# Cross-attention and mixture-of-experts kernel: the second context projection issued directly behind the first

**Trace summary.** How to read it: one execution, slowest core, us unless ns; L and a number is a source line. 1 busy time by engine, 2 the same in 40 slices (tenths; PEclk the granted TensorE clock), 3 DMA queues, 4 the chain that set the end, 5 groups by cost and what they waited for, 6 DMA issues and landing times.

```text
span 159.0 us, 3663 instructions
## 1 busy us (share of the span) xinstructions
PE 147.9 (93%) x1210; PEld 143.4 (90%) x1210; DVE 112.5 (71%) x410; ACT 101.6 (64%) x281; POOL 79.7 (50%) x141
## 2 busy tenths in 40 slices
PE   7998979569799899999999999999999999999993
PEld 7988979458699899999999989999999999999992
DVE  6358779796886888758775788568857676855381
ACT  3178677637789889648863895478739547925200
POOL 3340534218600399149513970399039717988080
PEclk9999999999999999999999999999999999999999
DMA  5799900000290074007500570039005802914802
GB/s 155 218 344 237 217 20 0 2 4 0 70 198 4 6 165 101 4 4 169 128 4 2 138 165 4 0 87 207 12 0 130 177 0 68 213 26 113 188 4 66
DMA packets 10413, 14.51 MB, mean 91 GB/s; under 512 B 1243, under 2 KB 8859, under 8 KB 9371
## 3 DMA queue, kind: packets, MB, share of 16 engines
q1 hardware_dynamic: 10107, 13.89, 37.2%
q10 hardware_dynamic: 288, 0.39, 0.9%
HBM read 13.10 MB, written 1.18 MB: 90 GB/s over the span
## 4 chain that ended last, share of the span: by engine, by line
PE 76%; ACT 9%; DVE 7%; POOL 3%; issue 3%; POOLq 0%; DVEq 0%; ACTq 0%
PE Y L931 18%; PE GU L776 9%; PE GU L778 9%; PE GU L777 9%; PE GU L782 3%; PE BQ L887 3%; PE BQ L931 3%; PE BT L827 2%; PE BK L776 2%; PE BT L828 2%; PE BQ L839 2%; PE BQ L846 2%; PE BQ L848 1%; PE BK L778 1%; PE BK L777 1%
## 5 line engine op out<-in xcount | busy, mean ns | idle before, releaser
L313 POOL TENSOR_TENSOR hid<-wbs,mul 128x256 f32<-128x256 f32 x60 | 42.7, 749 | 5.3 <-PE Y L931 4.9
L630 DVE TENSOR_TENSOR mul<-GU,sil 128x256 f32<-128x256 f32 x64 | 26.7, 421 | 16.6 <-ACT sil L416 16.1
L416 ACT ACTIVATE sil<-GU 128x256 f32<-128x256 f32 (+1 forms) x72 | 26.4, 381 | 6.2 <-PE GU L778 6.0
L931 PE MATMUL Y<-wd,hid 128*128 128x128 f32 x252 | 29.9, 275 | 0.0
L931 PEld LDWEIGHTS Y<-wd,hid 128*128 128x128 f32 x252 | 29.0, 192 | 0.0
L301 POOL TENSOR_TENSOR x<-s2c,xc 128x256 f32<-128x256 f32 x8 | 5.9, 732 | 32.3 <-DVE xc L563 32.3
L776 PE MATMUL GU<-hT_hi,wg_hi 128*128 128x256 f32 x64 | 19.6, 306 | 1.0 <-DVE mul L630 1.0
L778 PE MATMUL GU<-hT_hi,wu_lo 128*128 128x256 f32 x64 | 18.1, 283 | 0.0
L776 PE MATMUL GU<-hT_hi,wu_hi 128*128 128x256 f32 x64 | 18.1, 282 | 0.0
L778 PE MATMUL GU<-hT_hi,wg_lo 128*128 128x256 f32 x64 | 18.0, 281 | 0.0
L777 PE MATMUL GU<-hT_lo,wg_hi 128*128 128x256 f32 x64 | 18.0, 281 | 0.0
(11 more groups left out here) (180 smaller groups left out, 407.4 us busy)
## 6 DMA issues: line engine op xcount, KB each, us to landing
wbs<-w_rows SPq DMA_DIRECT2D x16, 512.0 KB, 5.6
out<-yout SPq DMA_DIRECT2D x8, 128.0 KB, 6.0
x_all<-x SPq DMA_DIRECT2D x4, 128.0 KB, 5.7
wg<-wg_in SPq DMA_DIRECT2D x1, 512.0 KB, 7.4
wu<-wu_in SPq DMA_DIRECT2D x1, 512.0 KB, 8.4
x_all<-x SPq DMA_DIRECT2D x1, 512.0 KB, 8.8
wd<-wd_in SPq DMA_DIRECT2D x1, 512.0 KB, 6.6
c_all<-ctx_in SPq DMA_DIRECT2D x4, 120.0 KB, 5.7
```

What stands on the lines that cost most here:

```text
L313: tt(hid[:, f % 2, c - 1, :], wbs[:, f % 2, c - 1, :], mul[:, f % 2, c - 1, :], ALU.mult)\
L416: fn(sil[0:p, c % GR, :], GU[c % GR][0:p, 0:N], ACT.Silu).then_inc(s_sil, 1)
L630: tt(mul[:, f % 2, c - 1, :], GU[c % GR][:, N:2 * N], sil[:, c % GR, :], ALU.mult).then_inc(s_mul, 1)
L931: last = mm(out_bank(f)[:, b * 128:(b + 1) * 128], src[:, b * 128:(b + 1) * 128], wd[:, c, :], start=(c == 0 and b == 0), stop=(c == NF - ...
```

**Old kernel.**

| what | value |
|---|---|
| time, median of 3 | 160.6 us |
| profiled execution | 160.83 us, span 159.0 us |
| TensorE matmuls | 147.9 us busy (93%) |
| VectorE | 112.5 us (71%) |
| ScalarE | 101.6 us (64%) |
| GpSimd | 79.7 us (50%) |
| chain that ended last, TensorE's share | 76% |
| granted TensorE clock | 9 tenths or more in all 40 slices, mean 1.0 |
| f32r matmul, 256 columns, second of a product (L777, 64 of them) | mean 281 ns |

**Reference program.**

```python
# x: (16, 128, 128), ctx: (16, 120, 128), all float32
n = layernorm(x)
Qc, Ks, Vs = linear(n, Wq_c), linear(ctx, Wk_s), linear(ctx, Wv_s)
char2sub = softmax(Qc @ Ks.T * scale) @ Vs
Qs, Kc, Vc = linear(ctx, Wq_s), linear(n, Wk_c), linear(n, Wv_c)
sub2char = interpolate_120_to_128(softmax(Qs @ Kc.T * scale) @ Vc)
gate = sigmoid(concat(char2sub, sub2char) @ Wg.T + bg)
x = x + gate * char2sub + (1 - gate) * sub2char
h = layernorm(x)
p = sigmoid(h @ gate_w + gate_b)            # 16 experts, the best 2, weights normalised
out = x + h + mlp_shared(h) + sum_k p_k * mlp_expert_k(h)   # mlp: silu(h @ wg) * (h @ wu) @ wd, inner size 64
```

**Patch.** In the main loop, `ctx_queries(n)` is issued directly behind `char_keys(n)`, ahead of the first downs and of `probs_t`. It stood behind the last downs, ahead of `transpose_x(n)`. Nothing else changes: the work, the buffers and the waits are the same.

```diff
                 gate_up(t, 0)
                 if n < NG:
                     char_keys(n)
+                    ctx_queries(n)
                 if t == 2:
                     pe.wait_ge(s_ffn[4], 32)
                 if t > 1:
...
                     for c in range(4, NF):
                         down(t - 2, c)
                 if n < NG:
-                    ctx_queries(n)
                     transpose_x(n)
                 if t + 2 < NG:
                     mix_tokens(t + 2)
```

**Predicted.** TensorE was taken to bound the kernel from turn 1 on. Terms 0.35 + 0.85 + 0.22 + 0.22 - 0.24 gave +1.4 us; less 0.2 for catching up, 161.8 us was predicted, range 160.8 to 162.7.

**Effect.** Change in run time: +1.5%.

The changed kernel takes 162.97 us (median of 4 runs, 162.31 to 163.47), the kernel before 160.44 us in the same comparison: ratio 1.0153, 95% interval 1.0111 to 1.0195. It is slower by 2.5 us, where 161.8 us was forecast with a range up to 162.7. The profiled execution took 162.31 us at a mean granted clock of 1.0; the three other runs, 162.83 to 163.47 us, had a mean of 0.989. All ratios and intervals here compare undisturbed executions alone, those within 1.5% of the fastest of their kernel.

What follows compares the result with a forecast made beforehand.

Steps and rivals of the forecast that it cites:

- That TensorE bounds turns 1 to 4, so that a wait adds in full: From turn 1 on, TensorE was taken as the bound, busy 147.9 of 159.0 us, so added queue time lengthens the kernel.
- That turn 0 swallows its wait: Turn 0: a delay of about 0.8 us, swallowed by TensorE's later 1.00 us wait for VectorE's mul.
- The waits of turns 3 and 4: Start of turns 3 and 4: TensorE waits 0.22 us each for VectorE's second read of BK.
- The wait of turn 2: Start of turn 2: next work at 63.40, VectorE's read of BK ends at 64.18, so TensorE waits near 0.85 us.
- The saving of 0.24 us: Turns 2 to 4: one change from plain to rounded operands fewer per turn, gaining 0.08 us in each.
- The cut of 0.2 us for engines that catch up: Taken off the sum: VectorE and ScalarE may catch up during turn 1's delay, shrinking turn 2's wait.
- Turn 1, forecast +0.35 us: Turn 1: no downs fill the gap, `probs_t` starts 0.76 us later and mix_tokens about 0.35 us later.

**Why the prediction had the side right and the size wrong.**

**The main cause.** The change makes TensorE wait for a PSUM bank once in each of turns 0 to 4: the second projection writes BK, which VectorE frees only after it has normalised the next probabilities and read the value mix. With the bank freed ahead of the normalisation, and the projection still directly behind the first one, the kernel took 160.38 us against 160.65 us of the kernel before on that chip, ratio 0.9999 (0.9977 to 1.0020), where the change as it is has 1.0153 (1.0111 to 1.0195). With the projection behind the first four down products, where the bank is free, it took 160.34 us (0.9985, 0.9964 to 1.0006).

**That TensorE bounds turns 1 to 4, so that a wait adds in full: right.** The listed waits in turns 1 to 4 were four of 0.25 to 0.32 us; these turns grew by 1.7 us, and the turns behind them gave nothing back: turn 5 lasts 14.35 us in both kernels, turn 6 11.42 and 11.39. With the change in turns 1 to 4 alone the kernel took 162.41 us, ratio 1.0089.

**That turn 0 swallows its wait: right at full clock, but for 0.17 us.** TensorE waited 2.01 us for the bank, and a later wait for VectorE shrank from 1.00 to 0.32 us; the turn grew by 0.17 us.

**The waits of turns 3 and 4, forecast as 0.22 us each, 0.14 us less a saving: wrong, this is the step that failed.** They cost 0.55 us each. The step priced the wait by the kernel before: VectorE's end, plus 0.06 us, less the start of the next work. Three parts were missed. The first matmul into the bank starts 0.14 us after VectorE's end, where 0.06 us was taken. The trace of the kernel before shows both delays: 0.06 us from the normalisation of turn 0 to the transposes (35.93 to 35.99), and 0.15 us from VectorE's rest of the split context to the first matmul of the value mix into this bank. VectorE's read ended 1.05 us after the turn's first matmul (79.78 to 80.83), where it was 0.88 us in the kernel before (79.26 to 80.14). The first matmul after the stall is followed by the next after 0.20 us instead of 0.12. The parts add up: 0.22, 0.08, 0.17 and 0.08 make 0.55.

The 0.17 us belongs to something that came back: in the kernel before TensorE stood 0.19 us late at the end of turns 2 and 3, ahead of the value mix, for VectorE's rest of the split context. In turn 3 the logits stood at 92.24 and the mix at 92.90, after the change at 93.30 and 93.77; VectorE's small operation on the row maxima took 0.62 us in that execution and 0.30 after the change. Without this delay TensorE opens the next turn that much nearer to VectorE's read. With the projection behind the first four downs, where it waits for nothing, turns 2 and 3 last 16.40 us instead of 16.58, and the read ends 1.06 us into turn 3. So turn 3 pays 0.55 and gets 0.19 back, +0.36; turn 4 has nothing to get back (16.13 before, 16.10 with the bank freed first), +0.53.

**The wait of turn 2, forecast as 0.85 us: too large for the profiled execution, about right for another.** The wait cost 0.49 us there and the turn grew by 0.30, since 0.19 came back as in turn 3. The forecast took VectorE's timing from an execution in which the normalisation lasted 1.14 us beside a GpSimd addition:

```profile
62.48 0.75 POOL L305 TENSOR_TENSOR x2h<-x,h 128x256 f32<-128x256 f32 x1
...
62.64 1.14 DVE L544 TENSOR_TENSOR probn<-prob,rinv 128x512 f32<-128x512 f32 x1
```

In the changed kernel this addition ran from 62.18 to 62.93, the normalisation started at 62.74 and lasted 0.74 us, and the bank was free 0.98 us after the turn's first matmul instead of 1.50. In a second execution of it `one_hot`, VectorE's step ahead of the normalisation, took 1.50 us instead of 0.80 beside two GpSimd additions, the bank was free after 1.32 us, and the wait cost 0.83 us. The Trainium skill (SBUF — State Buffer, "Who interferes with whom") says that a VectorE `tensor_tensor` with both inputs in SBUF contends with GpSimd's reads and that the order of issue decides which of the two is held; the 1.14 us beside the usual 0.69 agree with it, as this normalisation began 0.16 us after the addition and ended 0.55 us behind its end, and the one of 0.74 us also ended 0.55 us behind it.

**The saving of 0.24 us: wrong.** The first matmul of the projection lasts 0.36 us behind the downs and 0.29 us behind the first projection when it need not wait, but nothing is saved: behind the downs it starts 0.03 us after the last of them, where others start 0.11 to 0.12 us apart. Counted from start to start, the three matmuls add 0.36 us to TensorE's queue at either place (turn 4 before, turn 3 with the bank freed first).

**The cut of 0.2 us for engines that catch up: not seen as such.** Turn 2 had its wait in every profiled execution with the projection at the new place and VectorE's old order.

**Turn 1, forecast +0.35 us: +0.52.** The transposes began 0.90 us later in the turn instead of the 0.76 that was forecast, the token mixes 0.42 instead of 0.35; the other 0.10 us came behind the mixes, and its cause is open. With the bank freed first 0.2 us of the 0.52 stay, in a run whose later normalisation holds the transposes of this turn back, so what the place itself costs in turn 1 is not separated.

**The sum.** Forecast were +1.4, cut to +1.2; the turns of the profiled executions give +1.85 at full clock. Against the forecast turns 3 and 4 bring 0.61 us more, turns 0 and 1 0.34, the cut that did not come 0.2, and turn 2 brings 0.47 less. The +1.85 us is a ratio of 1.0115, inside the measured interval (1.0111 to 1.0195), and alone it would have meant 162.3 us. So the mis-sized terms bring the time near the upper end of the forecast's range, and another 0.7 us of the measured +2.5 takes it beyond. No term of the forecast stands for this rest, and its cause is open, except for what one more execution shows. A second profile of the changed kernel, 162.81 us, has a span 0.59 us longer than the first: 0.26 of it in the start ahead of turn 0, before the clock fell, and 0.33 in turn 2's wait for the same bank.

**The clock.** Three of the four runs of the changed kernel had a mean granted clock of 0.989, and the prediction named no term for it. That it made them longer is not shown. In the second profile TensorE ran at 1.2 instead of 2.4 GHz for 3.4 us just ahead of turn 0; that put turn 0 off by 0.63 us, and turn 0 was 0.65 us shorter in return. On another chip five runs of the kernel before with a mean clock of 0.987 to 0.989 took 160.20 to 161.20 us, and the fourteen with 0.999 or more took 159.97 to 161.06. With the 2 us wait filled by sixteen matmuls on zeros all ten runs had a clock of 0.998 or more and still took 162.31 to 162.93 us. The clock can cost much where it falls inside turn 0: with the change in turn 0 alone one execution fell to 1.2 GHz at the end of the 2.00 us wait, for 6.8 us, and turn 0 took 2.1 us more than at full clock. The Trainium skill (TensorE: Matmul & The Clock Gate, "What's actually happening") says that a gate sets the clock according to how busy TensorE has been recently. The falls came behind stretches in which it was busy 2.33 and 1.88 of 4.00 us, which agrees, but the first profile of the changed kernel, busy 1.85 of 4.00 us ahead of the end of the same wait, kept the full clock.

**What stays open.** How often the clock falls because of the change. With the change in turn 0 alone eight of ten runs took more than 162 us, where the kernel before had eight of 26 on that chip and none of 19 on another; that is a hint, not a proof. The filled wait took only 0.26 us off the median. What was tried does not separate the wait of turn 0 from the waits ahead of it.

**What to carry to other kernels.**

Before a matmul group is moved forward, look up who last read the bank it writes and when, and add the whole delay: to the release, to TensorE's start (0.14 us at this bank, 0.06 at other waits of this kernel), and the slower start behind a stall; the wait that a profile lists (0.31 us here) was 0.24 us less than its price (0.55 us): 0.16 us are covered by the record of the matmul before, 0.08 us lie in the slower start. If the reader is held by work that nobody waits for yet, let it free the bank first: exchanging two steps of VectorE's queue brought 160.38 us, against 160.65 of the kernel before on that chip, where the move alone had cost 2.5 us. The timing of another engine taken from one execution is good to some tenths of a us only: the bank came free 0.98 us into turn 2 in one execution of the changed kernel and 1.32 us in another.

**What the runs showed of the hardware that was not expected.**

The same instructions can differ by 2.1 us in one turn through the granted clock alone (turn 0 with 16.00 us at 2.4 GHz, 18.12 us with 6.8 us at 1.2 GHz), and yet 3.4 us at 1.2 GHz just ahead of that turn cost nothing in the end, since a wait took it up. A chip differs from another in how often a program is slow: 8 of 26 runs of the kernel before were above 162 us on one, 0 of 19 on another. VectorE's normalisation took 0.69 or 1.14 us for the same shape, and `one_hot`, at the same place of the loop, 0.80, 1.50 or 2.18 us. From VectorE's end to the start of the matmul that waited for it the records show two delays, 0.14 to 0.15 us for the five waits for BK and 0.05 to 0.06 us for the waits on the normalisation and on `mul`; what decides between them is not shown.
